# A four-layer transformer step on one core: the second attention by blocks of positions, with the mixtures' chunks between its score rows

## The chip, the cores and the metric

One core of a Trainium2 chip runs the whole program. The metric is the time of one execution on the device, in microseconds (us). Engines are called PE (TensorE), DVE (VectorE), ACT (ScalarE), POOL (GpSimd) and SP (SyncE, which here only issues DMAs). Each engine works through its own instruction list in order and waits on semaphores.

## The reference

The input is x of shape 4 x 512 x 256 (batch, position, width), fp32. Four layers follow one another, each added to x:

```
x = x + attention_a(layernorm(x))     # 16 heads of 128, causal, biases
x = x + mixture(layernorm(x))
x = x + attention_b(layernorm(x))     # 16 heads, low-rank queries (64) and keys/values (64), 64 rotary columns
x = x + mixture(layernorm(x))         # the same mixture weights again
```

The mixture reads its first axis as time: the axis of length 4 (the batch of the attentions) is its sequence, and the 512 positions are its independent rows. So its work for positions 128c to 128c+127 needs those positions alone, in all four batches:

```
x = silu(x_prev*conv_w0 + x*conv_w1);  q = silu(x@Wq);  k = x@Wk;  v = x@Wv;  g = x@Wg     # k, q rotated
p = softmax over 2 of v@router; one-hot of its argmax; a running count of it along the axis of 4
o_l = sum over m <= l of (q_l . k_m) * [same route] * p_l / count_l * v_m, by 16 heads
out = (silu(g) * headwise_normalised(o)) @ Wout
```

Attention b's scores are softmaxed over positions up to the query's own, so queries of positions 128c to 128c+127 need keys of blocks 0 to c only.

## The kernel before

A function plan() writes one list of steps, STEPS; every engine walks this one list and emits its own part of each step, so the list is the order of work on each engine. after(n, step) puts a step n flushes later. PSUM has 8 banks; inside the attentions scores use banks 0 to 2 in turn, transposed probabilities 3 and 4, all else ("acc") 5 to 7. A bank is taken again only when its last reader is done.

- **Accurate matmuls.** Most products are made from a high and a low fp32r half of each operand, in three passes (three_pass, L830 to L832: high x high, low x high, high x low). The high half is an ACT copy (L1097), the low half a DVE subtraction (L1360). Values of attention b (L1074) and the transposes (L841, L836, L975) are plain fp32.
- **Start.** X and the weights of the first two heads (raw <- wa, 1 MB in one DMA) are loaded; POOL scales a part of the weights (L1726), ACT and DVE split all 2048 columns (step a_w0) before the first projection on PE (L830).
- **Attention a**, 64 units (batch, head), untouched by the change but for the start and for the score scale, which moves from the weights into the DVE pass over the scores (L1423, a tensor_tensor_reduce that adds the mask, and makes the negated row maximum).
- **Mixture 1** (m_ steps, w = 0): four chunks c of 128 positions, in a hand-written order (MIX_ORDER[0]), two deep. Per chunk: m_norm (normalise on ACT and DVE, 8 transposes), m_conv0/1 (two taps, Silu L1221, split), m_gates (four 416-column products, Silu L1232), m_kv0 to 3, m_qk0 to 3 (DVE products), m_route, m_sums, m_coef, m_products (POOL L1820, DVE L1572), m_total (DVE L1586, POOL L1829), m_variance (ACT Sqrt L1258), m_scale (POOL L1836), m_turn, m_out (x added, L1614). Between the chunks, b_weights(0 to 3) absorbs attention b's weights for four heads each: each waits for seven DMAs (load_heads) that SP issues once the step before is done.
- **Attention b**, 64 units: all 16 heads of batch 0, then of batch 1, and so on. Per batch a "latent" block (normalise, 8 transposes, 4 low-rank products, keys, each split in halves). Per head a query (L1045, L1046), its rotation (DVE L1678, POOL L1861) and its split (ACT, DVE L1360 b_Ql<-b_qr,b_Qh). Four score rows i of 128(i+1) columns (b_scores), each: PE three passes, DVE L1423, ACT Exp L1147 with the row sum, DVE reciprocal L1430, POOL multiply L1759 (for i = 0 ACT, L1154), PE transposes b_turnp(n, i) six steps later, ACT copy to PT. Per pair of heads b_values (L1074, 16 instructions, the two heads in the two halves of the array's columns), the split of its result U, b_out (12 three-pass instructions a pair and half), and the addition to X (L1697).
- **Mixture 2** (w = 1): as mixture 1 (MIX_ORDER[1]), after its weights were loaded and prepared a second time (m_logit, m_centre, m_keys, m_split at the end of attention b). Each chunk's four tiles are stored when added.

The layernorms between layers take ACT's Sqrt (L1104) over all 16 tiles at once.

## Time and profile before

| | |
|---|---|
| Runs (3) | 1400.65, 1402.52 (median), 1403.34 us |
| The profiled execution | 1402.86 us, of which the span from first to last instruction is 1401.0 us |
| Mean granted TensorE clock | 0.956 |
| Busy, share of the span | PE 89%, DVE 72%, ACT 63%, POOL 49% |
| Chain that ended last, by engine | PE 59%, DVE 21%, ACT 12%, POOL 3%, issue 3% |
| Attention a / mixture 1 / attention b / mixture 2 | to about 706 / 829 / 1290 / 1401 us |

A matmul's duration in the trace holds its way through the array, so consecutive matmuls overlap: what one costs is the distance from its start to the next one's. Sums of durations on DVE and ACT are likewise larger than the busy time, since neighbours overlap a little.

### The profile page before, as it was taken

The page shows a single profiled execution, that of the slowest core. Times are in us where ns is not written, and L with a number is a line of the kernel's source. Part 1 is how long each engine was busy: PE and PEld are TensorE (multiplying, and loading weights), DVE is VectorE, ACT ScalarE, POOL GpSimd, SP SyncE. Part 2 cuts the span into 40 slices and gives each one's busy share as a digit, 9 for nine tenths or more (in the row PEclk, how much of TensorE's full clock was granted, in tenths as well). Part 3 has the DMA queues.
Part 4 walks back from the last instruction along what each step waited for, and adds up shares of the span by engine and source line. Part 5 has one row for each costly group of instructions (what it writes and reads, how often), then busy time and mean ns, then how long its engine had stood idle before and what let it go on. Part 6 is the DMA issues. An engine that isn't in the chain of part 4 may idle for free.

```text
span 1401.0 us, 23499 instructions
## 1 busy us (share of the span) xinstructions
PE 1249.5 (89%) x8000; PEld 1082.1 (77%) x8000; DVE 1007.9 (72%) x2881; ACT 883.7 (63%) x2448; POOL 683.7 (49%) x713
## 2 busy tenths in 40 slices
PE   3899999999999999999966756999989999997784
PEld 3789999999999999999856755777667767775784
DVE  5676666666666666667738967778778878885696
ACT  3666666666666666666655415678768768776661
POOL 1734435253443525324437744466556556774453
PEclk9999999999999999999988968999999999999897
DMA  4000000000000000100021120000000000000001
GB/s 137 1 31 1 31 1 31 1 1 31 1 31 1 31 1 1 31 1 1 1 68 38 38 90 1 1 1 1 1 1 1 1 1 2 1 1 1 1 16 46
DMA packets 16199, 23.88 MB, mean 17 GB/s; under 512 B 5840, under 2 KB 13392, under 8 KB 15056
## 3 DMA queue, kind: packets, MB, share of 16 engines
q1 hardware_dynamic: 16080, 22.37, 5.0%
q8 instruction: 65, 1.06, 0.3%
q14 instruction: 54, 0.44, 0.1%
HBM read 20.27 MB, written 2.10 MB: 16 GB/s over the span
## 4 chain that ended last, share of the span: by engine, by line
PE 59%; DVE 21%; ACT 12%; POOL 3%; issue 3%; DMA 1%; POOLq 0%; SPq 0%; DVEq 0%; ACTq 0%
PE bank L830 15%; PE bank L831 15%; PE bank L832 15%; PE bank L841 6%; PE bank L1074 4%; ACT b_probs L1147 3%; DVE bank L1423 3%; DVE m_oo L1586 2%; DVE b_qr L1678 2%; DVE stats L1348 1%; DVE b_Ul L1360 1%; ACT b_Qh L1097 1%; DVE b_Ql L1360 1%; ACT b_PT L1097 1%; DVE OP_lo L1360 1%
## 5 line engine op out<-in xcount | busy, mean ns | idle before, releaser
L1759 POOL TENSOR_TENSOR a_probs<-a_probs,a_rinv 128x128 f32<-128x128 f32 (+3 forms) x256 | 184.3, 721 | 382.4 <-DVE a_rinv L1430 382.2
L1423 DVE CUSTOM_DVE_ANT_0 bank<-bank,mask 128x128 f32<-128x128 f32 (+3 forms) x512 | 249.3, 488 | 9.3 <-PE bank L832 7.5
L1147 ACT ACTIVATE a_probs<-bank,a_negmax 128x128 f32<-128x128 f32 (+3 forms) x256 | 135.1, 528 | 162.3 <-DVE a_negmax L1423 162.3
L1759 POOL TENSOR_TENSOR b_probs<-b_probs,b_rinv 128x256 f32<-128x256 f32 (+2 forms) x192 | 165.7, 870 | 133.4 <-DVE b_rinv L1430 127.0
L1147 ACT ACTIVATE b_probs<-bank,b_negmax 128x128 f32<-128x128 f32 (+3 forms) x256 | 134.7, 526 | 70.0 <-DVE b_negmax L1423 69.5
L841 PE MATMUL bank<-ident_f,b_probs 128*128 128x128 f32 x640 | 118.2, 283 | 20.0 <-ACT b_PT L1097 19.0
L1360 DVE TENSOR_TENSOR a_PTl<-bank,a_PTh 128x384 fp32r<-128x384 f32 (+2 forms) x256 | 115.9, 453 | 9.0 <-ACT a_PTh L1097 0.5
L1097 ACT ACTIVATE a_PTh<-bank 128x384 fp32r<-128x384 f32 (+2 forms) x256 | 105.1, 411 | 26.0 <-PE bank L841 25.5
L830 PE MATMUL bank<-OP_hi,a_W_hi 128*128 128x512 f32 x256 | 107.6, 420 | 13.6 <-DVE a_W_lo L1360 12.4
L1097 ACT ACTIVATE b_PT<-bank 128x128 f32<-128x128 f32 (+3 forms) x256 | 110.6, 433 | 12.0 <-PE bank L841 11.9
L841 PE MATMUL bank<-ident_f,a_probs 128*128 128x128 f32 x640 | 111.8, 273 | 5.8 <-DVE a_PTl L1360 5.8
L1861 POOL TENSOR_TENSOR b_qr<-b_qr,b_qt 64x512 f32<-64x512 f32 x64 | 82.0, 1281 | 63.6 <-DVE b_qr L1678 62.5
L841 PEld LDWEIGHTS bank<-ident_f,b_probs 128*128 128x128 f32 x640 | 73.3, 141 | 48.6 <-ACT b_PT L1097 38.4
L830 PE MATMUL bank<-OP_hi,b_Qh 128*128 128x128 f32 (+3 forms) x256 | 102.2, 399 | 4.2 <-DVE b_Ql L1360 3.3
L831 PE MATMUL bank<-OP_lo,a_W_hi 128*128 128x512 f32 x256 | 102.4, 400 | 0.0
L1363 DVE SCALAR_TENSOR_TENSOR a_Ql<-bank,a_bias,a_Qh 128x512 fp32r<-128x512 f32 x64 | 48.0, 750 | 75.1 <-ACT a_Qh L1125 75.1
L832 PE MATMUL bank<-OP_hi,a_W_lo 128*128 128x512 f32 x256 | 101.8, 398 | 0.0
L841 PEld LDWEIGHTS bank<-ident_f,a_probs 128*128 128x128 f32 x640 | 81.0, 141 | 17.9 <-DVE a_PTl L1360 7.5
L831 PE MATMUL bank<-OP_lo,b_Qh 128*128 128x128 f32 (+3 forms) x256 | 83.6, 327 | 0.0
L832 PE MATMUL bank<-OP_hi,b_Ql 128*128 128x128 f32 (+3 forms) x256 | 83.4, 326 | 0.0
L1363 DVE SCALAR_TENSOR_TENSOR a_Zl<-bank,a_bias,a_Zh 128x512 fp32r<-128x512 f32 x64 | 48.1, 751 | 47.1 <-ACT a_Zh L1173 47.1
L830 PE MATMUL bank<-a_Kh,a_Qh 128*128 128x256 f32 (+2 forms) x192 | 81.0, 422 | 0.0
(195 smaller groups left out, 4184.6 us busy)
## 6 DMA issues: line engine op xcount, KB each, us to landing
raw<-wa SPq DMA_DIRECT2D x8, 1024.0 KB, 4.8
X<-x SPq DMA_DIRECT2D x4, 512.0 KB, 7.8
b_wo<-wout_b SPq DMA_DIRECT2D x4, 512.0 KB, 4.4
out<-X SPq DMA_DIRECT2D x16, 128.0 KB, 1.8
b_qbt<-wqb_t SPq DMA_DIRECT2D x8, 128.0 KB, 2.5
b_wqraw<-wqb_pe SPq DMA_DIRECT2D x8, 128.0 KB, 4.4
raw<-wmix SPq DMA_DIRECT2D x2, 384.0 KB, 4.3
b_tabs<-rope_tab SPq DMA_DIRECT2D x1, 768.0 KB, 4.4
```

The source lines that it names most:

```text
L830: e.matmul(out_ap, w_hi, x_hi, start=start, stop=False)
L831: e.matmul(out_ap, w_hi, x_lo, start=False, stop=False)
L832: return e.matmul(out_ap, w_lo, x_hi, start=False, stop=stop)
L841: last = e.transpose(bank[k][:, P * j:P * j + P], probs[:, n % 2, i, P * j:P * j + P], ident_f[:, :])
L1074: last = e.matmul(bank[kb][64 * par:64 * par + 64, qs], CT[:, b % 2, j, :], PT[:, (2 * p + par) % 4, j, qs], start=(j == 0), stop=(j == TP ...
L1097: return e.activation(dst, src, ACT.Copy)
L1147: e.activation(probs[:, n % 2, i, 0:cols], bank[kb][:, 0:cols], ACT.Exp, bias=negmax[:, n % 8, i:i + 1], scale=-1.0, accum_out=rowsum[:, n ...
L1360: return e.tensor_tensor(lo, src, hi.bitcast(F32), ALU.subtract)
L1363: return e.scalar_tensor_tensor(out=lo, in0=src, scalar=b_ap, in1=hi.bitcast(F32), op0=ALU.add, op1=ALU.subtract)
L1423: e.tensor_tensor_reduce(s_ap, s_ap, mask[:, SEQ - cols:SEQ], -1.0, 3.0e38, ALU.add, ALU.min, (a_negmax, b_negmax)[w][:, n % 8, i:i + 1]). ...
L1759: e.tensor_tensor(pr, pr, (a_rinv, b_rinv)[w][:, n % 8, i:i + 1].to_broadcast([P, cols]), ALU.mult).then_inc(normed[w].next(n, i), 1)
L1861: e.tensor_tensor(qr[rows, n % 3, :], qr[rows, n % 3, :], qt[rows, p % 2, :], ALU.add).then_inc(q_sum.next(n), 1)
```

## The change

1. **Start.** The first weights come in four DMAs of 512 columns, unscaled; a_w0 becomes four steps, the first ahead of the transposes, and the statistics of batches 1 to 3 come after the first projections.
2. **Attention b by blocks of positions.** A unit is now (c, g, b): positions 128c to 128c+127, four heads 4g to 4g+3, batch b; 16 units for each c. Each of its four rows (one a head) has 128(c+1) columns. A latent block belongs to a c, for all batches. A query step makes one head for the 128 positions of all four batches. Rows are normalised in pairs (all on POOL, also the narrow ones), transposed by key block j (four transposes into one bank, one 512-column ACT copy), values take 256 columns, b_out sums two pairs of heads in PSUM and adds one tile of 256 to X. The first transposes of a unit wait for the last pair of its rows, which is multiplied two steps before.
3. **Plain fp32** in the scores, b_out, and the four latent products: one matmul (two instructions) for three passes; the splits of query, keys, latents, U and N go away.
4. **Mixtures in between.** Mixture 1 runs only chunk 0 alone, with all four b_weights. Chunks 1 to 3 of mixture 1 and chunks 0 to 2 of mixture 2 are spread over the 256 score rows ("slots"; a chunk takes 34), each mixture step ahead of a score row. Chunk 3 of mixture 2 comes alone at the end. All mixture buffers are single; the weights are prepared once. in_time() moves steps that free "acc" banks ahead of those that take them.
5. **Tables.** Silu becomes Tanh on ACT and one DVE instruction; Sqrt becomes a bit trick and three Newton steps on DVE (inverse_root, 11 small instructions), for each chunk's variance and for each layernorm, now by chunk ("ln").

```
+CHUNK = (
+    ("m_xn", 0), ("m_norm", 2), ("m_conv0", 3), ("m_conv1", 4), ("m_silu", 6), ("m_gate0", 9), ("m_gate1", 10),
+    ("m_gate2", 11), ("m_gate3", 12), ("m_kv0", 13), ("m_route", 14), ("m_qk0", 15), ("m_kv1", 15), ("m_count", 16),
+    ("m_qk1", 17), ("m_kv2", 17), ("m_qk2", 18), ("m_kv3", 18), ("m_qk3", 19), ("m_sums", 20), ("m_coef", 21),
+    ("m_products", 22), ("m_total", 25), ("m_variance", 27), ("m_root", 28), ("m_scale", 29), ("m_turn", 32),
+    ("m_out", 34),
+)
...
+    latent(0, -32)
+    for m in range(UNITS_B // BATCH):
+        queries(m)
+    chunk(0, 1, -6, 5)
+    latent(1, 39)
+    chunk(0, 2, 64)
+    latent(2, 103)
+    chunk(0, 3, 115)
+    latent(3, 167)
+    chunk(1, 0, 150)
+    chunk(1, 1, 189)
+    chunk(1, 2, 226)
     do("b_begin")
...
+    for slot in range(-32, TPB * UNITS_B + 24):
+        n, i = slot // TPB, slot % TPB
+        steps.extend(beside.pop(slot, []))
+        for c in range(TPB):
+            t = slot - 6 - (c == 0)
+            for j in range(c + 1):
+                u = (t - j) // TPB
+                if (t - j) % TPB == 0 and 0 <= u < UNITS_B and u // PER_C == c:
+                    do("b_turnp", u, j)
+        if 0 <= n < UNITS_B:
+            do("b_scores", n, i)
+            if i % 2 == 0 and (n or i):
+                do("b_normalise", n - (i == 0), 1 - i // 2)
...
+    do("ln", "m1", 3, NT, BATCH)
+    for name, _ in CHUNK:
+        do(name, 1, 3)
...
-                    three_pass(bank[kb][:, 0:cols], BQ_hi[:, n % 3, qs], BQ_lo[:, n % 3, qs],
-                               KC_hi[:, b % 2, n % 2, 0:cols], KC_lo[:, b % 2, n % 2, 0:cols],
-                               True, True).then_inc(scored[1].next(n, i), 1)
+                    e.matmul(bank[kb][:, 0:cols], qr[:, h % 8, b * P:(b + 1) * P], KC[:, b, i % 2, 0:cols],
+                             start=True, stop=True).then_inc(scored[1].next(n, i), 1)
...
+                    for j in range(c + 1):
                         for par in range(2):
+                            last = e.matmul(bank[kb][64 * par:64 * par + 64, 0:2 * P], CT[:, b, j, :],
+                                            by_key(PT, n)[:, j, par:4:2, :], start=(j == 0), stop=(j == c))
...
-                    e.activation(conv[:, f, :], conv[:, f, :], ACT.Silu).then_inc(silued.next(w, c, f), 1)
+                    e.activation(M_th[:, f, :], M_conv[:, f, :], ACT.Tanh, scale=0.5).then_inc(
+                        conv_tanh.next(w, c, f), 1)
...
+            def inverse_root(dst, v, spare, *key):
+                bits = dst.bitcast(I32)
+                e.tensor_scalar(bits, v.bitcast(I32), 1, None, ALU.logical_shift_right).then_inc(
+                    rooting.next(*key, 0), 1)
+                q.wait_ge(*rooting.after(*key, 0))
+                e.tensor_scalar(bits, bits, -1, 0x5F3759DF, ALU.mult, ALU.add).then_inc(rooting.next(*key, 1), 1)
+                for at in range(2, 2 + 3 * ROOT_STEPS, 3):
...
                 elif step == "m_total":
                     w, c = k
+                    q.wait_ge(*squared.after(w, c))
+                    e.tensor_tensor(oo[:, :, :], oo[:, :, :], qg[:, :, MIX_DK:MIX_LOGIT], ALU.mult).then_inc(
+                        gate_done.next(w, c), 1)
```

After a_end SP now issues load_heads(0) first, then the two wsw loads, then the rest.

## Rows read from the trace of the kernel before

**Rows 1.** Busy time by stage (window, length, then each engine's us, clock, DMA).
```profile
706.00:829.00 123.00, 84.34 (x512) 77.56 (x512) 90.14 (x177) 56.76 (x120) 75.91 (x50) 0.81 0.19 52
829.00:1290.00 461.00, 415.55 (x2648) 319.57 (x2648) 363.12 (x1123) 322.73 (x956) 263.12 (x279) 0.96 0.02 5
1290.00:1401.00 111.00, 75.81 (x448) 71.39 (x448) 78.59 (x147) 53.51 (x109) 47.57 (x33) 0.83 0.06 20
```

**Rows 2.** The chain that ended last (start, us, what), values of head pairs.
```profile
958.36 2.33 PE bank L1074 x16
970.15 2.33 PE bank L1074 x16
...
1045.37 2.33 PE bank L1074 x16
```

**Rows 3.** Busy time in one such period.
```profile
970.10:981.90 11.80, 11.64 (x81) 8.99 (x80) 10.46 (x33) 9.47 (x30) 7.47 (x9) 1.00 0.01 1
```

**Rows 4.** Timeline of PE in attention b (start, us, what).
```profile
969.52 0.40 PE L831 MATMUL bank<-OP_lo,b_Qh 128*128 128x512 f32 x1
969.75 0.40 PE L832 MATMUL bank<-OP_hi,b_Ql 128*128 128x512 f32 x1
970.08 2.37 PE L1074 MATMUL bank<-b_PT,b_CT 128*64 128x512 f32 x16
972.39 0.55 PE L841 MATMUL bank<-ident_f,b_probs 128*128 128x128 f32 x3
```

**Rows 5.** Timeline of PE's weight loads for those values.
```profile
970.56 0.14 PEld L1074 LDWEIGHTS bank<-b_PT,b_CT 128*64 128x64 f32 x2 [0.29 <-issue]
970.99 0.14 PEld L1074 LDWEIGHTS bank<-b_PT,b_CT 128*64 128x64 f32 x2 [0.29 <-issue]
```

**Rows 6.** Groups of instructions on DVE, 829 to 1290 us (busy, mean ns | idle before).
```profile
L1360 DVE TENSOR_TENSOR b_Ql<-b_qr,b_Qh 128x512 fp32r<-128x512 f32 x64 | 63.7, 995 | 13.9 <-ACT b_Qh L1097 13.5
L1423 DVE CUSTOM_DVE_ANT_0 bank<-bank,mask 128x512 f32<-128x512 f32 x64 | 44.4, 694 | 7.0 <-PE bank L832 5.3
L1678 DVE TENSOR_TENSOR b_qr<-bank,b_tabs 128x512 f32<-128x512 f32 x64 | 43.8, 686 | 0.2 <-PE bank L1046 0.2
...
L1430 DVE RECIPROCAL b_rinv<-b_rowsum 128x1 f32<-128x1 f32 x256 | 40.6, 159 | 8.1 <-ACT b_probs L1147 2.0
L1423 DVE DVE_READ_ACCUMULATOR2_ANT b_negmax<- 128x1 f32 x256 | 35.8, 140 | 0.0
...
L1423 DVE CUSTOM_DVE_ANT_0 bank<-bank,mask 128x128 f32<-128x128 f32 x64 | 18.4, 288 | 0.2 <-PE bank L832 0.2
```

**Rows 7.** Groups on DVE, 1280 to 1402 us.
```profile
L1551 DVE TENSOR_TENSOR m_sm<-m_sm 128x64 f32<-128x64 f32 x4 | 0.9, 225 | 0.1
```

**Rows 8.** Groups on ACT in the whole span.
```profile
L1258 ACT ACT_TABLE_LOAD x6 | 7.7, 1283 | 0.1
```

**Rows 9.** Groups on POOL, 829 to 1290 us.
```profile
L1759 POOL TENSOR_TENSOR b_probs<-b_probs,b_rinv 128x512 f32<-128x512 f32 x64 | 66.6, 1040 | 116.3 <-DVE b_rinv L1430 116.3
```

**Rows 10.** Timelines of DVE, then PE, at the start.
```profile
6.84 1.38 DVE L1356 TENSOR_SCALAR xn<-X,moments,rstd 128x256 f32<-128x256 f32 x4
...
19.05 3.58 DVE L1360 TENSOR_TENSOR a_W_lo<-raw,a_W_hi 128x2048 fp32r<-128x2048 f32 x1 [0.99 <-ACT a_W_hi L1097]
...
22.69 0.79 PE L830 MATMUL bank<-OP_hi,a_W_hi 128*128 128x512 f32 x1 [12.37 <-DVE a_W_lo L1360]
```

**Rows 11.** Timeline of PE in mixture 1: the first gates.
```profile
720.23 0.69 PE L830 MATMUL bank<-OP_hi,m_C_hi 128*128 128x416 f32 x1
```

**Rows 12.** Timeline of PE at the start of attention b: the first score row.
```profile
853.75 0.48 PE L830 MATMUL bank<-OP_hi,b_Qh 128*128 128x128 f32 x1 [3.32 <-DVE b_Ql L1360]
```

**Rows 13.** Timelines of DVE and POOL in mixture 2.
```profile
1364.90 2.43 DVE L1530 TENSOR_SCALAR m_sm<-m_sm 128x64 f32<-128x64 f32 x1
...
1364.87 2.40 POOL L1829 TENSOR_TENSOR m_yy<-m_oo,m_qg 128x1024 f32<-128x1024 f32 x1 [1.22 <-DVE m_oo L1586]
```

**Rows 14.** The chain that ended last, in the last chunk.
```profile
1376.63 2.45 POOL m_ov L1820
```

More of the change, by code:

```diff
@@ L286, in plan @@
+    flush()
+    for slot in sorted(beside):
+        steps.extend(beside[slot])
+    steps[before:] = in_time(steps[before:])
     do("b_end")
[L289 to L292 removed]
+    do("ln", "m1", 3, NT, BATCH)
+    for name, _ in CHUNK:
+        do(name, 1, 3)
     return steps
```

1373 lines of the change are left out of this document (670 added, 703 removed).

## The prediction

> **What bounds the kernel now.** I read the page's shares, then busy time by stage, then the chain of waits, then the timelines where a stage begins and ends. Attention a (to 706 us) has PE busy all the time and is changed at its start only. Of the 695 us behind it, the mixtures take 123 and 111 us with PE busy 84 and 76 us at a granted clock of 0.81 and 0.83; DVE, the busiest engine there, has 90 and 79 us [rows 1]. They are chains of dependent steps, not full engines. Attention b takes 461 us with PE busy for 416. In its even stretches a pair of heads takes 11.8 us (958.36 to 970.15) and PE has 11.64 of them: PE-bound [rows 2, 3]. The five pairs from 970.15 to 1045.37, with one latent block among them, take 75.2 us, 16.2 more than 5 x 11.8 [rows 2]. The first score row starts at 853.75 [rows 12]. So behind 706: front 148 us (706 to 854), body 436 (854 to 1290), end 111.
>
> **1. The start.** The first normalised tiles are there at 8.2, but the first projection starts at 22.69, behind the split of all 2048 weight columns on DVE (19.05 to 22.6) [rows 10]. With quarters of 0.9 us each, DVE's statistics moved behind, and 4 us for transposes and the splits of the tiles, it can start near 14: 9 us earlier. DVE then owes the statistics of three batches before the first score rows are read, so I count 5 of the 9. Bounds 0 and 9. It moves everything behind it, since PE is full in attention a.
>
> **2. The front, 706 to the first score row.** Chunk 0 alone, with four weight steps chained through DMA: in the kernel before, gates start at 720.2 [rows 11]. In the new one POOL splits the weights (about 8 us, as now) ahead of the low half of the convolved tile, so gates start near 727. Each later group is issued when POOL has split the one before (3 us), issues for 5 us, and lands some 4 us later: groups land near 732, 745 and 760, between which the chunk's products, totals and variance fit. m_turn follows group 4, and the output is added and measured near 772: 66 us. Then the latent block, four queries and rotations: now 829 to 854 [rows 1, 12]; I take 23 (the splits gone, four plain products of 1.7 us each and the Newton chain added). Front 89 for 148: minus 59. Bounds minus 70 (loads never late) and minus 48.
>
> **3. The body.** PE first, from start distances. A three-pass term of 512 columns costs 3 x 0.23 us (969.52 to 969.75) [rows 4]. Plain fp32 is shown by the values: of matmuls that fill one half of the array each, two 512-column instructions start together every 0.43 us (970.56 to 970.99), and the 16 instructions of a pair take 2.31 [rows 4, 5]. A whole-array matmul is two such instructions: 0.86 for 0.69 at 512 columns, in proportion 0.21 for 0.33 at 128, where three passes are bound by loads at 0.11 each. Summed over the four widths that is 2.14 for 1.92, plus 0.22 a unit; b_out plus 0.3 a pair; values minus 0.15 a pair (2.31 to 2.14). So 11.8 becomes 12.4 a pair, times 32: 396 us. Three latent blocks, 4 x 1.7 and 0.9 of transposes: 23. Six mixture chunks: PE is busy 76 us for four at clock 0.83, about 16 us a chunk at full clock [rows 1]: 96. PE's body: 515 us.
>
> DVE: it loses the query split (0.995 each, 64 us), U's, half the reciprocals and half the additions to X [rows 6]. A unit of the narrowest block keeps 4 x (0.29 + 0.14) + 2 x 0.16 + 0.69 + 0.35 + 0.39 = 3.5 us, and 4.2 on average; busy time is 0.84 of such sums (10.46 in a period whose durations sum to 12.4) [rows 3, 6]. A chunk takes 79/4 = 20 now [rows 1], plus four instructions for the gates and two for silu, nearly 0.7 each, and some 23 small ones at 0.2 [rows 6, 7]: 28 us. First block of 64 slots: DVE 47 + 28 + 8 for a latent = 83. PE there: a unit has four rows of 0.21, four transposes of 0.11, values 0.43, b_out 0.86, a query and half a swap 0.7, 3.3 us, so 53 + 16 + 8 = 77. Each block further adds 4 x 0.21 + 4 x 0.11 + 0.43 = 1.7 us a unit, so PE is above DVE in the others (8.4 x 16 + two chunks = 166 against about 120 in the last). I add 15 us: 8 for the first block where neither hides the other, the rest for hiccups. Body 530 for 436: plus 94. ACT loses 40 us of query halves and 26 of narrow rows, gains ten a chunk, and stays under 300; POOL about 320.
>
> What may not hold is the cover. The row chain (DVE 0.83, ACT 0.9, reciprocal 0.16, POOL 2.1 for a pair of 512, since one takes 1.04 [rows 9], semaphores 0.4) is 4.4 us, and the widest block gives it two slots, some 5 us; the block of 256 columns 3 us for 2.5 to 3.3. Before, each row had five to six steps. POOL's three products of a chunk (about 4.8 us) and its gate multiply stand in one line with those rows, and PE's transposes stand ahead of all its later work. Bounds of the body: 505 (nothing but PE) and 585.
>
> The Trainium skill has a rule that speaks against this. The trace: a 64-element DVE instruction, else 0.2 us, takes 2.43 us beside a POOL multiply of 2.40 that began with it [rows 7, 13]. "SBUF — State Buffer", section "SBUF: two separate sides", says that the pair of ports that VectorE shares with GpSimd is an exclusive lock for a whole instruction, taken by VectorE's two-port modes or two SBUF inputs. The trace agrees here. By that rule, mixing small SBUF instructions with a busy POOL costs DVE more than its durations, and the first rival prices this from rows.
>
> **4. ACT's tables.** Six loads at 1.28 us for Sqrt go, and those for Silu [rows 8]; in the stages alone they are within the front and end. Exp and Tanh side by side aren't shown by this trace. "ScalarE: Activation LUTs", section "Table sets: the hidden batching unit", puts tanh and exp into one set, which no run here shows yet. Taken at nothing; the other end is the third rival.
>
> **5. The end.** The body drains in 6 us (before, inside the 1290). One chunk alone: 706 to products at about 740 in the first chunk now, and from products to the end 24.4 us (1376.63 to 1401) [rows 14], plus 3 because Newton's chain meets POOL's multiply: 61. End 67 for 111: minus 44. Bounds minus 50 and minus 34.
>
> **Sum.** 1401.0 - 5 - 59 + 94 - 44 = 1387 us of span; 1.9 us lie around it (1402.86 in that execution), so 1389; that execution is 0.3 above the median. Predicted 1388, 1.0% faster. The break-even is a body of 544: I stand 14 us from it, and that is the weak point.
>
> **Rivals.**
> - *Slower: PE stalls behind DVE and POOL in the body.* The kernel before shows the price of foreign work in the row chain: a latent block costs 16.2 us for 6.4 of PE work (24 passes at 0.23, and 8 transposes), 10 lost [rows 2, 4]. With 7 lost for each of the 9 inserted blocks (six chunks, three latents) the body is 515 + 63 = 578, and the time 1436. For it: the shorter lead, and the port lock. Against: here the steps are spread over 34 slots, not packed in about four units, and DVE has less of the rows' own work. It decides from 3.2 us lost a block ((544 - 515)/9).
> - *Faster than I say: PE alone sets the body.* Body 507, front and end 8 shorter together, start 9: 1353. For it: 11.64 of 11.8 us now, with DVE busy for 10.46 [rows 3]. Against: the first block.
> - *Tables alternate.* Seven Tanh places a chunk, up to two loads each of 1.28: 18 us of ACT for each of six chunks, in the row chain; with half of it late, body 584 or more, 1442.
> - *A draw.* Body 540 to 548, within 3 us.
>
> **How the numbers follow.** Likeliest case 0.47 (1368 to 1398 by itself); PE alone 0.14; stalls 0.27; tables 0.04; a draw 0.08. Two in ten left outside: 1345 to 1435. 0.2% of the time is 2.8 us, what a measurement of this kernel can tell: faster 0.61, same 0.08, slower 0.31.
>
> **What would show it.** First projection near 14 us; first score row near 790; body (first score row to the last unit's addition) 520 to 540 with PE busy above 92% of it at clock 1.0 in its last two thirds, and DVE not above 85%; the first block of 64 slots about 90 us; one chunk of 61 us behind the body. A body above 544 with PE idle ahead of L841's successor, released by POOL's normalise, is the slower rival; ACT_TABLE_LOAD among Exp rows is the third. It is wrong if the front stays above 100 us, or if plain fp32 rows cost more than 0.86 us at 512 columns.

## The result, and the profile after

The changed kernel takes 1553.29 us (1551.62 to 1554.09, four runs) beside 1402.51 for the one before (1400.65 to 1403.34): a ratio of 1.108, 95% interval 1.106 to 1.109. It is 10.8% slower; 1388 was forecast, 1% faster, with a range up to 1435.

The first view is busy time by stage of the kernel after; the columns are the window in us, its length, busy us of each engine (instructions), TensorE's granted clock, DMA share and GB/s. The windows are attention a, the front, the four blocks of attention b (128, 256, 384 and 512 columns, from first score row to first score row), what is behind the last score row, and last the body as a whole, from the first score row to the last output product.

```profile
core 0: us, PE busy (x) PEld busy (x) DVE busy (x) ACT busy (x) POOL busy (x), PEclk, DMA share, GB/s
0.00:702.60 702.60, 675.31 (x4392) 613.98 (x4392) 475.46 (x1440) 451.92 (x1266) 285.06 (x343) 0.99 0.06 18
702.60:796.45 93.85, 51.33 (x224) 38.20 (x224) 46.91 (x114) 21.70 (x48) 33.32 (x25) 0.67 0.27 76
796.45:914.10 117.65, 93.58 (x481) 72.71 (x482) 72.50 (x277) 48.71 (x179) 52.65 (x55) 0.90 0.00 1
914.10:1064.50 150.40, 125.70 (x670) 91.98 (x669) 96.89 (x304) 73.71 (x218) 68.59 (x57) 0.97 0.00 1
1064.50:1275.00 210.50, 165.85 (x827) 110.76 (x826) 121.52 (x357) 89.65 (x228) 87.45 (x60) 0.89 0.01 3
1275.00:1476.00 201.00, 172.35 (x889) 110.82 (x888) 121.10 (x302) 101.83 (x245) 95.25 (x56) 0.96 0.01 3
1476.00:1551.70 75.70, 38.98 (x230) 32.27 (x228) 35.89 (x93) 18.40 (x40) 17.15 (x10) 0.75 0.04 15
796.45:1495.80 699.35, 573.85 (x2976) 397.98 (x2976) 420.20 (x1263) 321.11 (x884) 309.57 (x231) 0.93 0.01 3
```

Against the stages of before [rows 1, 12]: attention a ends 3.4 us earlier, the front is 93.9 us for 148, what is behind the body 55.9 for 111, and the body 699.3 for 436. So 1401.0 - 3.4 - 53.9 + 263.1 - 55.1 = 1551.7, the new span. With the 6 us of drain counted to the body, everything outside it came within 6 us of the forecast, and 163 of the 165 us of error are in the body. There no engine is full: PE 82%, DVE 60%, ACT 46%, POOL 44%. That is the first thing to see, and it says what sort of fault to look for: engines that wait for each other.

The second view groups the same body by line on PE (busy us, mean ns of one | idle us just before, and who ended it):

```profile
L1118 PE MATMUL bank<-b_KC,b_qr 128*128 128x128 f32 (+3 forms) x512 | 190.0, 459 | 3.4 <-ACT b_probs L1217 2.4 <-POOL b_qr L1912 1.0
L1125 PE MATMUL bank<-ident_f,b_probs 128*128 128x128 f32 x640 | 105.5, 291 | 58.0 <-POOL b_probs L1820 54.7 <-ACT b_PT L1157 3.3
L1145 PE MATMUL bank<-b_N,b_U 128*128 128x256 f32 x256 | 73.5, 413 | 14.1 <-ACT b_U L1157 6.7 <-DVE b_qr L1757 5.2 <-DVE m_prod L1595 1.3
L897 PE MATMUL bank<-OP_hi,m_Ch 128*128 128x416 f32 (+4 forms) x144 | 54.1, 375 | 17.3 <-DVE m_prod L1595 8.5 <-DVE b_qr L1757 6.1 <-DVE b_qt L1748 1.7
```

Of PE's 125.5 idle us, 58.0 stand ahead of the transposes, and 54.7 of these were ended by POOL's normalisation. Most of the rest are small waits for a PSUM bank (released by DVE's products m_prod, b_qr, b_qt) or for ACT's copy of U. But DVE, ACT and POOL wait too:

```profile
L1497 DVE CUSTOM_DVE_ANT_0 bank<-bank,mask 128x128 f32<-128x128 f32 (+3 forms) x256 | 125.9, 494 | 162.9 <-PE bank L1118 162.0
L1217 ACT ACTIVATE b_probs<-bank,b_negmax 128x128 f32<-128x128 f32 (+3 forms) x256 | 135.1, 528 | 224.4 <-DVE b_negmax L1497 209.8 <-PE bank L1125 13.3
L1820 POOL TENSOR_TENSOR b_probs<-b_probs,b_rinv 128x256 f32<-128x256 f32 (+3 forms) x128 | 163.4, 1278 | 313.5 <-DVE b_rinv L1509 312.8
L1321 ACT ACTIVATE m_ov<-m_oo 128x1024 f32<-128x1024 f32 x6 | 6.3, 1057 | 21.2 <-DVE m_oo L1671 21.2
```

DVE's row maximum waits for PE's row, ACT's exponential for that maximum, POOL for DVE's reciprocal of ACT's row sum, PE's transposes for POOL, and the next rows stand behind these in PE's line: a ring, in which each engine's idle time is the lateness of another. One stretch shows how a chunk enters it. This is the timeline of the body from 972.6 (start, us, engine, line, what, count, idle before and its releaser):

```profile
972.61 3.82 DVE L1671 TENSOR_TENSOR m_oo<-m_oo,m_ov 128x768 f32<-128x768 f32 x3
973.57 1.78 POOL L1912 TENSOR_TENSOR b_qr<-b_qr,b_qt 64x512 f32<-64x512 f32 x1 [0.17 <-POOL b_probs L1820]
973.95 0.60 PE L1118 MATMUL bank<-b_KC,b_qr 128*128 128x256 f32 x2
975.28 0.60 PE L1118 MATMUL bank<-b_KC,b_qr 128*128 128x256 f32 x2
976.35 0.43 DVE L1497 CUSTOM_DVE_ANT_0 bank<-bank,mask 128x256 f32<-128x256 f32 x1
976.46 1.06 ACT L1321 ACTIVATE m_ov<-m_oo 128x1024 f32<-128x1024 f32 x1 [3.88 <-DVE m_oo L1671]
977.66 2.35 POOL L1885 TENSOR_TENSOR m_oo<-m_oo,m_qg 128x1024 f32<-128x1024 f32 x1 [2.31 <-ACT m_ov L1321]
977.87 0.37 ACT L1157 ACTIVATE b_U<-bank 128x256 f32<-128x256 f32 x1
978.39 1.38 PE L1145 MATMUL bank<-b_N,b_U 128*128 128x256 f32 x4 [2.52 <-ACT b_U L1157]
979.57 1.91 PE L1118 MATMUL bank<-b_KC,b_qr 128*128 128x256 f32 x4
```

The chunk's three totals hold DVE from 972.61 to 976.43 (3.82 us; where POOL did nothing beside them the same three took 2.28). The score row of 973.95 is finished at 974.55 and gets its maximum at 976.35. ACT's square of the totals stands idle for 3.88 us at the head of ACT's line; behind it stand an exponential and the copy of U, whose values were multiplied from 972.07 on; PE's output product waits 2.52 us for that copy. Behind it the four instructions of two rows take 1.91 us, where the two of one row took 0.60. The mean granted clock of 978.3 to 982.3 is 0.60 of 2.4 GHz, so mostly the lower level, 1.2 GHz. It was 1.00 from 968 to 978.3, a stretch in which PE was busy for 6.1 of 10.3 us.

### The profile page after: what moved, and what is told of

It reads as the page before. It is cut to its first block, busy times and chain, and to the rows that moved or that the text cites. A ratio compares the mean times of both kernels' runs of the same rounds, so it can differ in the third digit from the quotient of the medians.

```text
span 1551.7 us, 22344 instructions
## 1 busy us (share of the span) xinstructions
PE 1323.1 (85%) x7704; PEld 1070.7 (69%) x7704; DVE 970.3 (63%) x2881; ACT 805.9 (52%) x2222; POOL 639.5 (41%) x606
## 4 chain that ended last, share of the span: by engine, by line
PE 66%; DVE 18%; POOL 7%; ACT 4%; issue 3%; DMA 1%; SPq 0%; POOLq 0%; DVEq 0%; ACTq 0%
PE bank L897 14%; PE bank L899 13%; PE bank L898 13%; PE bank L1118 5%; PE bank L908 4%; PE bank L1136 4%; PE bank L1125 3%; DVE bank L1497 3%; PE bank L1145 2%; POOL b_probs L1820 2%; PE bank L1086 2%; POOL m_ov L1877 1%; DVE stats L1389 1%; DVE b_qr L1757 1%; DVE m_oo L1671 1%
## 5 line engine op out<-in xcount | busy, mean ns | idle before, releaser
L1820 POOL TENSOR_TENSOR b_probs<-b_probs,b_rinv 128x256 f32<-128x256 f32 (+3 forms) x128 | 163.4, 1278 | 313.5 <-DVE b_rinv L1509 312.8
L1118 PE MATMUL bank<-b_KC,b_qr 128*128 128x128 f32 (+3 forms) x512 | 190.0, 459 | 3.4 <-ACT b_probs L1217 2.4
L1125 PE MATMUL bank<-ident_f,b_probs 128*128 128x128 f32 x640 | 105.5, 291 | 58.0 <-POOL b_probs L1820 54.7
L1125 PEld LDWEIGHTS bank<-ident_f,b_probs 128*128 128x128 f32 x640 | 80.7, 149 | 96.0 <-issue 61.4
L1157 ACT ACTIVATE b_PT<-bank 128x512 f32<-128x512 f32 x160 | 95.0, 596 | 38.8 <-PE bank L1125 37.8
L1912 POOL TENSOR_TENSOR b_qr<-b_qr,b_qt 64x512 f32<-64x512 f32 x64 | 85.7, 1338 | 70.3 <-DVE b_qr L1757 62.6
L1136 PE MATMUL bank<-b_PT,b_CT 128*64 128x256 f32 x640 | 91.4, 419 | 11.2 <-DVE m_prod L1595 7.3
L897 PE MATMUL bank<-OP_hi,m_Ch 128*128 128x416 f32 (+4 forms) x192 | 71.3, 372 | 32.0 <-POOL m_Cl L1863 15.6
L1118 PEld LDWEIGHTS bank<-b_KC,b_qr 128*128 128x128 f32 x512 | 87.8, 203 | 15.0 <-issue 4.8
L1145 PE MATMUL bank<-b_N,b_U 128*128 128x256 f32 x256 | 73.5, 413 | 14.1 <-ACT b_U L1157 6.7
```

Of the source, the lines that this page charges most:

```text
L897: e.matmul(out_ap, w_hi, x_hi, start=start, stop=False)
L1118: e.matmul(bank[kb][:, 0:cols], qr[:, h % 8, b * P:(b + 1) * P], KC[:, b, i % 2, 0:cols], start=True, stop=True).then_inc(scored[1].next(n ...
L1125: last = e.transpose(bank[kb][:, P * i:P * i + P], by_row(b_probs, n)[:, i, P * j:P * j + P], ident_f[:, :])
L1136: last = e.matmul(bank[kb][64 * par:64 * par + 64, 0:2 * P], CT[:, b, j, :], by_key(PT, n)[:, j, par:4:2, :], start=(j == 0), stop=(j == c))
L1157: return e.activation(dst, src, ACT.Copy)
L1820: e.tensor_tensor(pr, pr, b_rinv[:, n % 8, rows].unsqueeze(2).to_broadcast([P, 2, P * (n // PER_C + 1)]), ALU.mult).then_inc(normed[1].nex ...
```

## The experiments

"Body" is first score row to last output product, as above, so the same stretch of work everywhere; only the first two expectations end it a little earlier and call it 690. All but the start alone are single runs, and the four runs of the changed kernel lie 2.5 us apart, so a difference of 3 or 4 us between two bodies says little. The theories have letters. A: the rows' own chain does not fit its lead. B: the chunks' steps stand in the rows' lines. C: plain fp32 costs PE more than counted. B was then divided: H, an in-order line stands while its head waits for another engine; L, the chunk's long instructions; K, too few PSUM banks. G: the clock that is granted behind gaps. Bodies without a row shown are read from the same view.

### Chunks and normalisation, one at a time and both

```diff
+    for c in range(1, TPB):
+        for name, _ in CHUNK[5 * (c == 1):]:
+            do(name, 0, c)
...
-    chunk(0, 1, -6, 5)
...
-    chunk(0, 2, 64)
...
-    chunk(1, 2, 226)
```

The added lines stand ahead of attention b; the four chunks of mixture 2 (w = 1) follow behind it in the same way.

> The changed kernel with no mixture chunk inside attention b: mixture 0's chunks all ahead of it, mixture 1's all behind, one chunk after the other (the whole gets longer by some six chunks of about 60 us, so only the body counts: first score row to last unit). Body of the changed kernel 690 us, of which its PE work by start distances is about 477. Theory A (row chain: the transposes stand only two slots behind the last normalised pair, so the chain DVE, ACT, reciprocal, POOL stands in PE's path whoever else is there): the body loses the chunks' PE work of about 96 and little more, 560 to 600. Theory B (the chunks: their DVE, ACT and POOL instructions stand in the rows' lines, and swell beside each other): the body falls to 430 to 470. Theory C (plain fp32 costs PE more than counted): PE stays above 95% busy and the body is near 594.

The second leaves out POOL's product; the transposes wait for the second reciprocal:

```diff
-                    q.wait_ge(*normed[1].after(n, 1))
+                    q.wait_ge(*inv[1].after(n, 1))
...
-                    e.tensor_tensor(pr, pr, b_rinv[:, n % 8, rows].unsqueeze(2).to_broadcast(
-                        [P, 2, P * (n // PER_C + 1)]), ALU.mult).then_inc(normed[1].next(n, half), 1)
```

> The changed kernel without POOL's multiply of the probabilities by the reciprocals (left out of the computation; the transposes wait for the second reciprocal instead). Theory A: the chain gets shorter by 0.65 to 1.9 us a pair of rows and by a handover, 1.5 to 3 us a unit where PE waited for it: body 560 to 630 instead of 690. Theory B: the chunks' lumps stay, POOL has only their work; body 650 to 680. Theory C: no change, 685 to 690.

> Both edits of the first two runs: no chunk inside attention b and no normalisation by POOL. Theory A: the body falls from the first run's value by 60 to 100 us, to 440 to 500. Theory B: it stands within 20 us of the first run's. If the two add up, the losses lie beside each other; if the sum of the two gains is more than the gain together, each covered part of the other's.

Windows of the kernel without chunks: its four blocks, then its body:

```profile
932.30:1012.10 79.80, 67.56 (x376) 50.16 (x377) 50.09 (x223) 41.00 (x160) 43.31 (x50) 0.98 0.00 1
1012.10:1118.60 106.50, 96.91 (x514) 70.05 (x514) 60.23 (x231) 58.59 (x181) 53.47 (x48) 0.97 0.00 1
1118.60:1252.60 134.00, 122.07 (x637) 76.64 (x636) 70.64 (x230) 74.50 (x192) 66.76 (x48) 1.00 0.00 1
1252.60:1398.00 145.40, 135.86 (x706) 79.82 (x704) 67.55 (x202) 87.05 (x202) 73.44 (x43) 1.00 0.00 1
932.30:1410.50 478.20, 434.20 (x2311) 284.60 (x2312) 251.59 (x894) 267.59 (x748) 240.76 (x191) 0.99 0.00 1
```

The bodies without normalisation, and with neither:

```profile
795.70:1428.30 632.60, 548.18 (x2975) 385.27 (x2976) 396.51 (x1263) 317.66 (x884) 146.42 (x103) 0.97 0.01 3
```

```profile
935.90:1372.20 436.30, 425.85 (x2311) 284.53 (x2312) 248.81 (x894) 262.91 (x748) 79.95 (x63) 1.00 0.00 1
```

Four bodies: 699, 478, 633, 436. The last is the key to the rest: with neither, PE is busy for 425.9 of 436.3 us at clock 1.00. So that is PE's own work for rows, transposes, values, outputs, queries and latent blocks in plain fp32, beside 419 forecast (396 + 23), and theory C (fp32 dearer than counted) falls. POOL's normalisation costs 42 us without chunks and 67 with them. The six chunks cost 197 and 221. Theory A expected 560 to 600 without chunks, theory B 430 to 470: the chunks are the larger part, but the rows' own chain has 42 of its own, which is why both theories were off: by 8 us for B without chunks, and by 3 and 17 in the run without normalisation (633, where A said 560 to 630 and B 650 to 680). With both edits the body fell by 42 from the first run's, between B's 20 and A's 60 to 100. The two gains, 221 and 67, are 25 more than the gain together, 263: so much each covered of the other.

The 221 can be split. In every stretch of these traces the granted clock is either at 2.4 or at 1.2 GHz. Half of PE's busy time at the lower level is therefore time lost to the clock, and what is left of the busy time is PE's work at full clock. Added up stretch by stretch over each body (us; the body is the sum of the other three; the lower rows are runs that follow below):

| Kernel | Body | PE idle | Lost to the lower clock | PE's work at full clock |
|---|---|---|---|---|
| changed | 699.3 | 125.5 | 42.5 | 531.4 |
| no normalisation | 632.6 | 84.4 | 18.5 | 529.7 |
| no chunks | 478.2 | 44.0 | 5.0 | 429.2 |
| neither | 436.3 | 10.4 | 1.7 | 424.2 |
| DVE's and POOL's long instructions cut | 641.2 | 87.8 | 23.0 | 530.4 |
| ACT's and PE's cut too | 641.6 | 86.6 | 46.8 | 508.2 |
| four banks | 661.8 | 102.8 | 28.9 | 530.1 |
| rows first | 650.5 | 92.3 | 28.2 | 530.0 |
| three chunks | 579.2 | 81.3 | 16.3 | 481.6 |
| three chunks, two of them spread | 597.3 | 90.0 | 26.3 | 481.0 |
| fillers | 713.1 | 98.1 | 29.6 | 585.4 |

The last column comes out within 2 us of 530 wherever PE does the full work of all six chunks, which says that the clock column is read rightly. A chunk's work is thus 102 / 6 = 17 us (16 was forecast). The 221 are 102 of work, 81 of idle time and 38 of lower clock; per chunk 17, 13.6 and 6.3, 36.9 together. Some expectations further down still go by 96 for the work and 44 for the clock.

The starts of DVE's row maxima, set slot by slot beside those of the kernel without chunks, show the price of one chunk over its 36 slots: 37.5, 37.3, 37.6 and 37.5 us for the chunks from slots 64, 115, 150 and 189, in the blocks of 256 to 512 columns (a slot more or less at the ends moves them by up to 3 us). It does not grow with the width of the rows beside it. Outside, alone, one chunk takes 45 us (three in 135.8 ahead of attention b) or 53 (four in 210.9 behind it), at a granted clock of 0.67; four side by side, as the kernel before has them, take 123 and 111 us [rows 1], 30.8 and 27.8 each. Between the rows a chunk is thus cheaper than alone, but dearer than it was among its own kind.

### The lead of the transposes

```diff
-            t = slot - 6 - (c == 0)
+            t = slot - 6 - (c == 0) - 2 * (c < 2)
...
-            t = slot - 8 - c - (c == 0)
+            t = slot - 8 - c - (c == 0) - 2 * (c < 2)
```

> The changed kernel with the transposes, values and outputs of the units of blocks 0 and 1 issued two slots (half a unit) later, nothing left out. Blocks 0 and 1 take 118 and 150 us now. Theory A: each unit gains most of what PE waits ahead of its transposes there: blocks 0 and 1 together 225 to 245 instead of 268, blocks 2 and 3 unchanged. Theory B: the lumps are longer than two slots, 255 to 268. Theory C: 268.

> No chunk inside attention b, and the transposes, values and outputs of blocks 0 and 1 two slots later. The first run of this kind had blocks of 79.8, 106.5, 134.1 and 145.4 us against 75.0, 95.3, 120.6 and 133.2 with POOL's normalisation left out as well; the later transposes alone (chunks inside) won 13.1 us in block 0, lost 3.4 in block 1 and won 3 to 4 in each of the others. Theory A (the rows' own chain, longer than two slots): the delay covers the chain where buffers allow it: block 0 at 75 to 77, block 1 at 95 to 100, blocks 2 and 3 unchanged. If blocks 0 and 1 stay within 2 us of 79.8 and 106.5, the 42 us between 478 and 436 are no matter of the lead.

With chunks: body 683.1, 16 less; block 0 104.5 us for 117.6, block 1 153.8 for 150.4. The first two blocks together take 258.3 for 268, inside theory B's band. Without chunks the answer is plainer. Blocks 0 and 1, then the body:

```profile
931.70:1001.80 70.10, 64.33 (x369) 47.58 (x369) 48.18 (x217) 39.48 (x155) 42.77 (x49) 1.00 0.00 1
1001.80:1097.40 95.60, 93.11 (x514) 67.51 (x513) 60.88 (x237) 57.92 (x181) 53.64 (x49) 1.00 0.00 1
931.70:1389.80 458.10, 428.59 (x2311) 280.75 (x2312) 250.24 (x894) 266.86 (x748) 240.87 (x191) 1.00 0.00 1
```

79.8 and 106.5 became 70.1 and 95.6, and PE's idle time fell from 44.0 to 29.5: the lead is worth 20 us of 478. The row chain is longer than two slots there. In blocks 2 and 3 the lead was left alone, since only two units of probabilities fit in the buffer; there the normalisation costs 134.0 - 120.6 and 145.4 - 133.2 (the second of each pair from the kernel with neither), 26 of the 42 us.

### What a chunk is made of: consumers, lengths, banks

Gate products and value copies one slot behind PE's products, the square two slots behind the totals (steps m_mult, m_keep, m_square split off m_gate, m_kv, m_total):

```diff
-    ("m_products", 22), ("m_total", 25), ("m_variance", 27), ("m_root", 28), ("m_scale", 29), ("m_turn", 32),
...
+    ("m_mult0", 10), ("m_gate2", 11), ("m_mult1", 11), ("m_gate3", 12), ("m_mult2", 12), ("m_kv0", 13),
...
+    ("m_qk3", 19), ("m_sums", 20), ("m_coef", 21), ("m_products", 22), ("m_total", 25), ("m_square", 27),
```

> The changed kernel, nothing left out; of each chunk DVE's gate product and ACT's copy of the values stand one slot behind PE's products, and ACT's square two slots behind DVE's totals, instead of in the same step. The runs so far: body (first score row to last output product) 699 us changed, 478 without chunks, 633 without POOL's normalisation, 436 with neither; PE's own work 426 plus 96. So six chunks add 221, of which PE's work is 96. Theory H (an engine's line stands while the head of it waits for another engine inside the same chunk step: DVE idle 39.7 us ahead of the gate products, ACT 34.2 ahead of the value copies and 21.2 ahead of the squares): body 620 to 655. Theory L (the chunk's long DVE and POOL instructions stand in front of the rows' short ones): 690 to 700. Theory K (three banks for eleven kinds of products: PE waits for a bank): a bank is now held longer, 700 to 720.

Body 698.8, the same: theory H's 620 to 655 did not come, L's 690 to 700 did. DVE's 40 us of idleness ahead of the gate products, ACT's 40 ahead of the value copies and its 21 ahead of the squares were gone. In their place DVE's wait ahead of the row maxima had grown from 163 to 189 us, and ACT's ahead of the exponentials from 224 to 249 and ahead of the copies of transposes from 39 to 70. Removing a wait at the head of a line gave nothing here, since what stood behind it was late too.

Next, the chunk's long instructions are cut to an eighth of their elements, here the totals:

```diff
-                        e.tensor_tensor(oo[:, m_:BATCH, :], oo[:, m_:BATCH, :], ov[:, at_:at_ + n, :],
+                        z = MIX_DV if (w, c) == (0, 0) else 32
+                        e.tensor_tensor(oo[:, m_:BATCH, 0:z], oo[:, m_:BATCH, 0:z], ov[:, at_:at_ + n, 0:z],
```

> The changed kernel with DVE's large instructions of every chunk but the first cut to an eighth of their elements (convolution tap, silu, gate product, products with the keys, sums over heads, first product, totals, variance; the rest of those elements is left out of the computation). Each wait and each instruction stays. They take about 110 us of DVE's 420 in the body now. Theory H: the waits stay, body 670 to 690. Theory L: 620 to 650. Theory K: banks come free a little sooner, 680 to 690.

> As the run before, and also POOL's instructions of every chunk but the first cut to an eighth (products, gate, scaling, low half of the convolved tile; left out of the computation), some 64 us of POOL's 318. Theory H: another 10 to 20 us less than the run before (ACT's square waits for the totals, and these for POOL). Theory L: another 30 to 50 us less, body 590 to 610. Theory K: as the run before.

> The changed kernel with the chunks' large instructions on DVE, POOL, ACT and PE's gate and key and value products all cut to an eighth in every chunk but the first (left out of the computation); every instruction, semaphore and bank stays. DVE and POOL cut alone gave a body of 641. What is left above 478 is the price of the chunks' order and handovers alone, with next to no work in them. Theory H (waits at the head of an in-order line): still 560 or more. Theory L (lengths, PE's included): 500 to 530.

Bodies of the three, DVE alone, DVE and POOL, and all four engines:

```profile
795.20:1456.30 661.10, 557.24 (x2975) 388.65 (x2976) 373.53 (x1263) 320.96 (x884) 297.75 (x231) 0.95 0.01 3
```

```profile
795.20:1436.40 641.20, 553.41 (x2975) 385.93 (x2976) 364.43 (x1263) 319.94 (x884) 254.31 (x231) 0.96 0.01 3
```

```profile
797.90:1439.50 641.60, 554.96 (x2976) 387.57 (x2976) 365.19 (x1263) 296.55 (x884) 253.95 (x231) 0.92 0.01 3
```

DVE's long instructions are worth 38 us, half-way between the bands of H and L, POOL's 20 more, as H had it, and ACT's and PE's nothing. My expectation for the last was badly made: it took a chunk cut to an eighth for one with next to no work, where PE still has 508 us of work at full clock, 79 more than without chunks. That is 22 less than before this cut (530), and yet PE was busy as long (555.0 and 553.4), since the granted clock fell from 0.96 to 0.92 and took 24 us more. PE's idle time did not move (87.8 and 86.6). So this run does not tell H from L, though by the letter of the expectation it is H's. The shorter instructions on ACT gave PE no idle time back, and PE's own gain went to the lower clock.

```diff
-            return ring("all", range(8)) if alone else ring("acc", (5, 6, 7))
+            return ring("all", range(8)) if alone else ring("acc", (2, 5, 6, 7) if in_body else (5, 6, 7))
...
-                take((step, *k), ring("s", (0, 1, 2)), exped[w], *k)
+                take((step, *k), ring("s", (0, 1) if in_body else (0, 1, 2)), exped[w], *k)
```

in_time() counts four banks accordingly.

> The changed kernel with four PSUM banks instead of three for everything but rows and transposes in attention b, and two instead of three for score rows; nothing left out. Theory K: PE's waits for a bank released by DVE's key products and rotations (about 50 us in the trace) go: body 650 to 670. Theory H and theory L: 685 to 700, or longer by what two row banks cost, up to 720.

> The changed kernel with later transposes in blocks 0 and 1 and four banks for the products, two for rows; nothing left out. Alone these gave bodies of 683.2 and 661.8 for 699.3. Independent causes add up: 646 and the whole near 1498. If the banks' gain was the same waiting seen at another place, 655 to 662.

> The changed kernel with later transposes, four banks, and the chunk's consumers a slot later; nothing left out. Without the last edit the body is 658.3. Theory H with the banks as its cover (with three banks the later gate product only held a bank longer): 625 to 640. Theory L or K: 655 to 665.

The bodies are 661.8, 658.3 and 666.8; the first:

```profile
796.00:1457.80 661.80, 559.03 (x2976) 387.88 (x2976) 421.65 (x1263) 319.44 (x884) 308.63 (x231) 0.95 0.01 3
```

One bank more for everything that is not a row or a transpose gives 37.5 us back although the rows lose one, inside theory K's band: 23 of idle time and 14 of clock. The rows pay for it: PE's wait ahead of them, 3.4 us in the changed kernel, is now 37.7, nearly all of it for an exponential to free a row's bank:

```profile
L1119 PE MATMUL bank<-b_KC,b_qr 128*128 128x128 f32 (+3 forms) x512 | 191.6, 460 | 37.7 <-ACT b_probs L1218 36.6 <-POOL b_qr L1913 0.8
```

The later transposes give 16 alone and 3.5 on top of it, far from the 16 that independent causes would give, so both treat one waiting. Consumers a slot later cost 8.5 even with the fourth bank, where theory H said 625 to 640.

### Spacing of the chunk's steps, and the order in a slot

Mixture 1 (w = 0) ahead of attention b, three chunks of mixture 2 (w = 1) inside; then the first two of them at double spacing. The expectations number the mixtures 0 and 1. The second run against the first:

```diff
-            side(at + slot, name, w, c)
+            side(at + wide * slot, name, w, c)
...
-    chunk(1, 0, 80)
-    chunk(1, 1, 152)
+    chunk(1, 0, 80, 0, 2)
+    chunk(1, 1, 152, 0, 2)
```

> Mixture 0's chunks all ahead of attention b; of mixture 1's, three inside it, from slots 80, 152 and 226, with the spacing of the changed kernel; nothing left out. Reference for the next run. All theories that price a chunk by itself: 478 + 3 x 37 = 590 us of body, and the stretches of slots 80 to 150 and 152 to 222 each 37 us longer than in the kernel without chunks. If chunks disturb each other (two mixtures' chunks and latent blocks overlapping), less: 560 to 580.

> As the run before, but the first two of the three chunks have double spacing: each step of the chunk twice as many slots behind the chunk's start. Theory H (an in-order line stands because the next step of the chunk comes up before the other engine has done its part): each of the two costs 20 to 28 us instead of 37, body 20 to 34 shorter than the run before. Theory L (lengths) and theory K (banks): no change, within 6 us. If it is the clock alone that sets the price, no change either.

```profile
934.70:1513.90 579.20, 497.91 (x2647) 338.24 (x2648) 336.61 (x1089) 296.22 (x820) 274.89 (x212) 0.97 0.01 4
```

```profile
935.10:1532.40 597.30, 507.35 (x2647) 341.68 (x2648) 330.40 (x1089) 295.82 (x820) 274.15 (x212) 0.95 0.01 3
```

579.2 is 101 above the body without chunks, 33.7 a chunk instead of 36.9. That lies in the upper end of the band that I had given to chunks that disturb each other (560 to 580), not at the 590 of prices that simply add up: six chunks are some 3 us dearer each than three. At double spacing the body is 18 us longer, the two chunks 49 and 40 us for 37 and 34. Theory H, on which I had staked 20 to 28, is contradicted, and L and K, which said no change, did not foresee it: more room between a chunk's steps makes it dearer. Some 10 of the 18 us are lower clock, the rest idle time. The chunk touches more slots; a bank that waits for its consumer two slots on is also held for four. Which of the two is behind it was not separated.

```diff
-        steps.extend(beside.pop(slot, []))
         for c in range(TPB):
...
+        steps.extend(beside.pop(slot, []))
         flush()
```

> The changed kernel with later transposes and four banks (body 658.3 so far), and in every slot the steps beside the rows (chunks, queries, latents) put behind the slot's transposes, row, normalisation, values and outputs instead of ahead of them; nothing left out. Theory H: the row's steps no longer stand behind the slot's chunk step, but each chunk step now stands ahead of the next slot's; the same waits one place on: 650 to 665. Theory of order (what is first in the slot is what is late): 620 to 640.

650.5, 7.8 less than its reference and just inside theory H's band, outside the other's. This is the best of the interleaved kernels that leave nothing out: 1506.6 us in one run, 107 slower than the kernel before on that chip.

### Filling PE's gaps

```diff
+FILL = 4
...
+                    for _ in range(FILL if j == 0 else 0):
+                        e.transpose(bank[kb][:, 0:P], ident_f[:, :], ident_f[:, :])
                     q.wait_ge(*normed[1].after(n, 1))
...
+                    for _ in range(FILL):
+                        e.transpose(bank[kb][:, 0:P], ident_f[:, :], ident_f[:, :])
                     q.wait_ge(*u_kept.after(n))
```

> The changed kernel with four transposes of the identity, which nobody reads, put ahead of PE's wait for the normalised rows of each unit and four more ahead of its wait for U: 512 instructions of 0.11 us at full clock, 55 us of PE work if none of them fell into a gap. Theory G (the granted clock falls because PE stands in gaps, and the lower clock costs 44 us): clock 0.97 or more in the body, PE's own work at full speed, body 660 to 690. If the gaps cost only what they last, the fillers in them are free and the rest adds 10 to 35 us: 710 to 735.

> The same fillers in the kernel with later transposes, four banks and the rows first in each slot, whose body is 650.5 with PE busy for 558 (28 above 434 + 96) and idle for 92. Theory G: 630 to 648. Otherwise 655 to 690.

Body of the first, with the fillers in it:

```profile
796.30:1509.40 713.10, 615.05 (x3487) 445.64 (x3488) 421.81 (x1263) 321.97 (x884) 309.19 (x231) 0.95 0.01 3
L1125 PE MATMUL bank<-ident_f 128*128 128x128 f32 x256 | 40.0, 280 | 0.0
L1147 PE MATMUL bank<-ident_f 128*128 128x128 f32 x256 | 40.0, 280 | 6.7 <-DVE b_qr L1762 4.5 <-DVE m_prod L1600 1.3 <-DVE m_conv L1573 0.8
```

713.1 and 672.6: 14 and 22 us longer than without, both in the bands that speak against theory G. The clock went from 0.93 to 0.95 only, and from 0.94 to 0.96. In the first the fillers add 54 us of work at full clock (585.4 for 531.4); 27.4 fell into idle time, and 12.9 of the 42.5 us lost to the lower clock came back: 54 - 27.4 - 12.9 = 13.8. Theory G, that nearly all of the clock's part can be had back by keeping PE at something in those places, is not borne out; a third of it came back, and the fillers cost more than that.

### The start alone

```diff
+            for part in range(4):
+                cols = slice(512 * part, 512 * part + 512)
+                e.dma_start(raw[:, cols], wa[0][:, cols]).then_inc(dma_w0[part], 16)
...
-            e.dma_start(raw[:, 0:GWORDS], wa[0]).then_inc(dma_w[0], 16)
```

a_w0 is split and the statistics stand behind it as in the change; the scaling of the weights stays.

> The kernel before with the change's start alone: the first weights loaded and split in four quarters, the statistics of batches 1 to 3 behind them. The changed kernel ended attention a at about 696 for 706. All theories: 1389 to 1394 us, 0.6 to 0.9% faster than before; if the ten microseconds came from the scaling that the change dropped too, 1396 to 1402.

1399.53 (ten runs) against 1401.54 (thirteen): a ratio of 0.9985, interval 0.9975 to 0.9994. So the start alone is faster than the kernel before by 0.15%, much less than the 0.6 to 0.9% that I had expected: the "about 696" in my expectation was a misreading of the trace, which has 702.6. The time lies in the band that I had given to the dropped scaling, but there were no ten microseconds to explain. The first projection starts 8.3 us earlier (14.35 for 22.69 [rows 10]) and attention a ends 2.5 us earlier; the rest is given back, since up to 120 us PE waits 14.2 us for normalised tiles ahead of its transposes, for 8.4 before.

## Why the prediction was wrong, point by point

- **Start.** Forecast minus 5 (bounds 0 and 9); measured minus 3.4 in the changed kernel (minus 3.0 from last product of attention a to last product), where the first projection starts at 12.27, and minus 2 of the whole for the start alone. The mechanism was right, also that most of it is given back.
- **Front.** Forecast 89 us, measured 93.9. The first score row is at 796.45, near the 790 named. PE waits 15.5 us there for the transfers of wqb_pe, a little more than I had allowed for.
- **End.** Forecast 61 us for the chunk behind the body, measured 55.9 from the last output product to the end.
- **PE's work in the body.** Forecast 515, measured 531 at full clock: 424 with neither chunks nor normalisation (419 forecast), 102 for the chunks (96 forecast) and 5 that come with the normalisation's gaps. The scaling of plain fp32 from the values [rows 4, 5] was right: in the kernel with neither, a row of 512 columns starts at 1299.79 and the next instruction at 1300.65, 0.86 us on.
- **The body.** This is the step that failed. 530 and 6 of drain were forecast, 699.3 measured: 163 us of the 165 by which the time was missed. The term was PE's 515 plus 15, "8 for the first block where neither hides the other, the rest for hiccups": I took the engine with the most work for the bound and gave 3% on top, from a stretch of the kernel before in which PE had 11.64 of 11.8 us [rows 3]. What stood in place of the 15 is 168 us above PE's work of 531: 125.5 in which PE stood idle and 42.5 that the lower clock took. The rows' own chain has 49 of them (44.0 and 5.0, the kernel without chunks), and the chunks add 119 beyond their work on PE.
- **The cover.** I had written its weak point down (a chain of 4.4 us against a lead of 5, 3 against 2.5 to 3.3 in the block of 256 columns) and then let it cost nothing. Later transposes gave 20 us back in blocks 0 and 1 without chunks. The normalisation costs 12 to 13 us in each of blocks 2 and 3 even where no chunk stands in the four lines.
- **DVE.** Forecast 28 us a chunk; measured (420.2 - 251.6) / 6 = 28.1. Its share, 60%, lies under the 85% I named as the limit. A right sum of busy time that does not bound the stage was no protection.
- **The slower rival** was the right mechanism: PE idle ahead of the transposes, released by POOL's normalisation, as "what would show it" said. Its price was 7 us for each of nine blocks, scaled down from the 10 that one latent block of the kernel before loses, and it gave 1436. Measured by the same rule it is 168 / 9 = 18.7 us a block. A chunk has 61 instructions on DVE alone ((1263 - 894) / 6 from the windows), and costs 20 us beyond its work on PE. The rival should have been priced by what a chunk puts into the other three lines, not by a latent block.
- **The range** ended at 1435, 1 us short of this rival's own time, while 0.31 of the chances stood with rivals at 1436 and above. Its lower end for the body, 505 for "nothing but PE", lay under the 515 of PE's own sum.
- **The tables.** ACT loads two tables in the whole span, at 0.7 and 25.8 us, with Exp and Tanh side by side through all of attention b:

```profile
L1164 ACT ACT_TABLE_LOAD x1 | 1.3, 1283 | 0.7 <-PEq L1983 0.7
L1207 ACT ACT_TABLE_LOAD x1 | 1.3, 1283 | 0.0
```

The third rival falls, and "ScalarE: Activation LUTs", section "Table sets: the hidden batching unit" of the Trainium skill, which puts tanh and exp into one set, agrees with this trace.

Where the gain went, then: start, front and end gave 112 us, for the 108 forecast. The body took 263 back: 221 for six chunks at 37, each of which had cost 28 to 31 among its kind, and 42 because attention b by blocks takes 478 us even without chunks, for 436 before. The Trainium skill says in "Perfetto Trace Analysis", section "Optimization Strategy", that kernels whose busiest engine changes over time may gain by interleaving those regimes. The runs bear this out against chunks that come one after another: 1623.2 us with none in attention b, 1553.3 with six. They do not against the kernel before, whose four chunks run side by side: a chunk costs 45 to 53 us alone, 37 between rows, and 28 to 31 among other chunks. Chunks side by side with each other around the new attention b were not tried.

What stays open: how the 20 us that a chunk costs beyond its PE work divide by cause. Banks (37 us in all), DVE's lengths (38), POOL's (20) and the lead (16) were each shown, but they overlap, so they are not parts of one sum: the lead and the banks together gave 41, not 54. The clock's part moved with most of these edits (from 42.5 to 28.9 with four banks, to 23.0 with the long instructions cut, to 18.5 without normalisation), but no edit changed the clock alone.

## What to carry to other kernels

An idle share is not room. Before work is put between the steps of a pipelined stage, work out the price of what it adds to every in-order line that the stage's chain passes, and compare it with what the same work costs side by side with more of its kind; here 37 us against 28 to 31. Do not take the fullest engine for the bound where the chain between two of its instructions only just fits its lead: here such a chain cost 42 us with nothing beside it. Add the chain's lateness, and check the PSUM ring, which every added product shortens for all others.

## What the runs showed of the hardware

DVE's additions from SBUF take longer beside POOL's work there. In the changed kernel the three totals of a chunk, the same elements each time, first beside a POOL multiply, then with POOL doing nothing (DVE and POOL at 1464, DVE at 1221):

```profile
1464.54 3.77 DVE L1671 TENSOR_TENSOR m_oo<-m_oo,m_ov 128x768 f32<-128x768 f32 x3
1464.71 2.52 POOL L1820 TENSOR_TENSOR b_probs<-b_probs,b_rinv 128x1024 f32<-128x1024 f32 x1 [2.53 <-DVE b_rinv L1509]
1221.62 2.28 DVE L1671 TENSOR_TENSOR m_oo<-m_oo,m_ov 128x768 f32<-128x768 f32 x3
```

3.77 us for 2.28. A mean over a group hides this. The last of the three totals (256 elements) has a mean of 822 ns over six chunks, but four of the six took 425 ns, with no POOL instruction beside them, and two took 1.31 and 1.93 us, beside one. It goes the other way too: POOL's addition for a rotated query takes 1.78 us beside the totals in the timeline above, and 1.26 to 1.29 in 54 of 64 cases. That is what the port rule quoted in the prediction says ("SBUF — State Buffer", section "SBUF: two separate sides", of the Trainium skill), and the trace agrees. The price here is 1.5 us for the three totals, where the small instruction of [rows 13] paid 2.2.

TensorE's clock also falls in the middle of a busy stage: 1.00 from 968 to 978.3, where PE was busy for 6.1 of 10.3 us and idle for the last 2.5, and 0.60 in the four microseconds behind. Over the body the mean is 0.93, and 42.5 us of PE's busy time are lost by it, beside 5.0 in the kernel without chunks and none in the one with later transposes as well.
